# The convolution's second norm one tile further behind, its centring from a residual split in two rounded-fp32 halves

## The edit

The ln4 centring of tile n-1 in step n becomes that of tile n-2, the ln4 variance moves from n-2 to n-3, and so do all the parts of ln4 on other engines. The centring is no longer one fp32 matmul of X, but two F32R matmuls: of x_hi, a rounded copy of the tile made by ScalarE, and of x_lo, the remainder, which GpSimd makes. x_hi and x_lo have one buffer each. A last round of ln4 is added behind the steps.

```diff
--- before.py
+++ after.py
@@ -1398,12 +1398,16 @@
             pad_lo = sbuf(ctx, "pad_lo", [P, 2, HH + 2, PADW], F32R)
             xn3 = sbuf(ctx, "xn3", [P, 2, TW])
             xn4 = sbuf(ctx, "xn4", [P, 2, TW])
+            CENR = sbuf(ctx, "centre_r", [P, P], F32R)
+            x_hi = sbuf(ctx, "x_hi", [P, TW], F32R)
+            x_lo = sbuf(ctx, "x_lo", [P, TW], F32R)
             cps = psum(ctx, "conv_psum", [P, 2, 512])
             ln3 = Norm(ctx, "ln3", 2, 1, depth=1, split=AVGR)
             ln4 = Norm(ctx, "ln4", 2, 1, depth=1, split=AVGR)
             consts, signed, zeroed, pad_hi_done, pad_lo_done, conv_done, x3_done = (
                 sem(ctx, "p5_" + s) for s in ("consts", "signed", "zeroed", "pad_hi", "pad_lo", "conv", "x3"))
-            average_ready = sem(ctx, "p5_average")
+            average_ready, centre_ready = sem(ctx, "p5_average"), sem(ctx, "p5_centre")
+            x_hi_done, x_lo_done = sem(ctx, "p5_x_hi"), sem(ctx, "p5_x_lo")
             stored = [sem(ctx, f"p5_stored{b}") for b in range(2)]
             V = 2 * KT
             LEAD = 3
@@ -1456,17 +1460,20 @@
                         mm.then_inc(conv_done, 1)
 
                     def centre4(n, m):
-                        pe.wait_ge(x3_done, n + 1)
-                        ln4.pe_centre(pe, n, m, tile(X, n))
+                        pe.wait_ge(x_lo_done, n + 1)
+                        wait(pe, ln4.normed, n - 1)
+                        xc = ln4.xc[:, m % 2, 0:TW]
+                        pe.matmul(xc, CENR[:], x_hi[:], start=True, stop=False)
+                        pe.matmul(xc, CENR[:], x_lo[:], start=False, stop=True).then_inc(ln4.centred, 1)
 
                     def step(n, m):
                         if exists(n + LEAD):
                             ln3.pe_centre(pe, n + LEAD, m + LEAD, tile(X, n + LEAD))
                         conv(n, m)
+                        if exists(n - 3):
+                            ln4.pe_var(pe, n - 3, m + 1)
                         if exists(n - 2):
-                            ln4.pe_var(pe, n - 2, m)
-                        if exists(n - 1):
-                            centre4(n - 1, m + 1)
+                            centre4(n - 2, m)
                         if exists(n + LEAD):
                             ln3.pe_var(pe, n + LEAD, m + LEAD)
 
@@ -1477,7 +1484,10 @@
                     ln3.pe_var(pe, LEAD - 1, LEAD - 1)
                     pe.wait_ge(signed, 1)
                     pe.wait_ge(zeroed, 8)
+                    pe.wait_ge(centre_ready, 1)
                     every_step(pe, step)
+                    ln4.pe_var(pe, NT - 3, 1)
+                    centre4(NT - 2, 0)
                     ln4.pe_var(pe, NT - 2, 0)
                     centre4(NT - 1, 1)
                     ln4.pe_var(pe, NT - 1, 1)
@@ -1485,14 +1495,23 @@
                 @block.scalar
                 def _(act):
                     act.activation(AVGR[:], AVG[:], ACT.Copy).then_inc(average_ready, 1)
+                    act.activation(CENR[:], CEN[:], ACT.Copy).then_inc(centre_ready, 1)
+
+                    def split_x(n):
+
+                        act.wait_ge(x3_done, n + 1)
+                        wait(act, ln4.centred, n)
+                        act.activation(x_hi[:], tile(X, n), ACT.Copy).then_inc(x_hi_done, 1)
 
                     def step(n, m):
+                        if exists(n - 2):
+                            split_x(n - 2)
                         if exists(n + LEAD):
                             ln3.act_square(act, n + LEAD, m + LEAD)
+                        if exists(n - 3):
+                            ln4.act_seed(act, n - 3, m + 1, 1)
                         if exists(n - 2):
-                            ln4.act_seed(act, n - 2, m, 1)
-                        if exists(n - 1):
-                            ln4.act_square(act, n - 1, m + 1)
+                            ln4.act_square(act, n - 2, m)
                         if exists(n + LEAD):
                             ln3.act_seed(act, n + LEAD, m + LEAD, 0)
 
@@ -1504,6 +1523,10 @@
                     act.wait_ge(consts, 48)
                     act.activation(cw[:], cwraw[:], ACT.Sign).then_inc(signed, 1)
                     every_step(act, step)
+                    split_x(NT - 2)
+                    ln4.act_seed(act, NT - 3, 1, 1)
+                    ln4.act_square(act, NT - 2, 0)
+                    split_x(NT - 1)
                     ln4.act_seed(act, NT - 2, 0, 1)
                     ln4.act_square(act, NT - 1, 1)
                     ln4.act_seed(act, NT - 1, 1, 1)
@@ -1540,13 +1563,14 @@
                         x = tile(X, n)
                         dve.scalar_tensor_tensor(out=x, in0=cps[:, m % 2, 0:TW], scalar=sf[:, 0:1], in1=x,
                                                  op0=ALU.mult, op1=ALU.add).then_inc(x3_done, 1)
-                        if exists(n - 2):
-                            norm4(n - 2, m)
+                        if exists(n - 3):
+                            norm4(n - 3, m + 1)
 
                     for k in range(LEAD):
                         norm3(k, k)
                     dve.wait_ge(consts, 48)
                     every_step(dve, step)
+                    norm4(NT - 3, 1)
                     norm4(NT - 2, 0)
                     norm4(NT - 1, 1)
 
@@ -1564,18 +1588,29 @@
                         pool.tensor_tensor(pad_lo[inside], rows(xn3[:, m % 2]), pad_hi[inside].bitcast(F32), ALU.subtract)\
                             .then_inc(pad_lo_done, 1)
 
+                    def split_x(n):
+
+                        pool.wait_ge(x_hi_done, n + 1)
+                        wait(pool, ln4.centred, n)
+                        pool.tensor_tensor(x_lo[:], tile(X, n), x_hi[:].bitcast(F32), ALU.subtract).then_inc(x_lo_done, 1)
+
                     def step(n, m):
+                        if exists(n - 2):
+                            split_x(n - 2)
                         if exists(n + LEAD):
                             ln3.pool_square_lo(pool, n + LEAD, m + LEAD)
                         if exists(n - 1) and exists(n + LEAD - 1):
                             lo3(n + LEAD - 1, (m + LEAD - 1) % V)
-                        if exists(n - 1):
-                            ln4.pool_square_lo(pool, n - 1, m + 1)
+                        if exists(n - 2):
+                            ln4.pool_square_lo(pool, n - 2, m)
 
                     for k in range(LEAD):
                         ln3.pool_square_lo(pool, k, k)
                         lo3(k, k)
                     every_step(pool, step)
+                    split_x(NT - 2)
+                    ln4.pool_square_lo(pool, NT - 2, 0)
+                    split_x(NT - 1)
                     ln4.pool_square_lo(pool, NT - 1, 1)
```

## What the kernel has to compute

```python
def _ln_c(v, eps=1e-06):                     # over the channels
    m = jnp.mean(v, axis=1, keepdims=True)
    s = jnp.var(v, axis=1, keepdims=True)
    return (v - m) / jnp.sqrt(s + eps)
...
x = x + _L1_conv_ref(_ln_c(x), L1_conv_weights, L1_conv_real_scaling_factor)
t = _to_tokens(x)                            # _ln_t: the same norm over the 64 channels, eps 1e-5
t = t + _L1_ffn_ref(_ln_t(t), L1_ffn_Wr, ...)
```

## Baseline

| | |
|---|---|
| time, median of 3 runs | 2404.21 us (2403.69 to 2405.23) |
| the profiled execution | 2403.72 us; its span 2401.8 us |
| granted TensorE clock, whole span | 0.936 of full speed |
| 1730 to 1900 us: busy PE, DVE, ACT, POOL | 170.0, 130.5, 109.3, 102.9 of 170 us; granted clock 1.00 |
| 1900 to 2060 us: busy PE, DVE, ACT, POOL | 159.2, 129.0, 104.3, 98.9 of 160 us; granted clock 1.00 |
| first and last start of a convolution matmul (L1454) | 1728.8 and 2066.2 us |
| L193 starts at 1909.33, L194 (its second half) at 1909.53 | 0.20 us from one F32R matmul to the next |

### One profiled run, no edit

How to read it: one execution, slowest core, us unless ns; L and a number is a source line. 1 busy time by engine, 2 the same in 40 slices (tenths; PEclk the granted TensorE clock), 3 DMA queues, 4 the chain that set the end, 5 groups by cost and what they waited for, 6 DMA issues and landing times. The chain is left out here.

```text
span 2401.8 us, 38781 instructions
## 1 busy us (share of the span) xinstructions
PE 2108.8 (88%) x11032; PEld 1052.5 (44%) x11032; DVE 1432.2 (60%) x3127; ACT 1337.8 (56%) x2447; POOL 940.9 (39%) x990
## 2 busy tenths in 40 slices
PE   7878576766899998999999989999699999469996
PEld 3432243443233333555555433333388887323332
DVE  6862268886344444666666444444378778518888
ACT  5650154333455554777777645555366666348875
POOL 3330000005777770111111477777266666202222
PEclk9988799876899999999999999999899999779998
DMA  6663543322654554555555244444001101123331
GB/s 205 209 150 94 112 113 95 96 67 91 163 119 110 135 127 108 140 139 139 139 139 139 66 93 93 93 102 84 11 35 39 39 35 39 35 62 115 110 107 69
DMA packets 171039, 243.63 MB, mean 101 GB/s; under 512 B 55699, under 2 KB 141812, under 8 KB 167732
## 3 DMA queue, kind: packets, MB, share of 16 engines
q1 hardware_dynamic: 148020, 209.72, 34.0%
q0 software_dynamic: 22912, 32.61, 5.7%
HBM read 157.98 MB, written 77.82 MB: 98 GB/s over the span
## 5 line engine op out<-in xcount | busy, mean ns | idle before, releaser
L1273 ACT ACTIVATE hidden<-hidden_psum,b 128x896 f32<-128x896 f32 x384 | 366.2, 1004 | 306.9 <-PE hidden_psum L1143 305.4
L1331 DVE SCALAR_TENSOR_TENSOR weighted<-y_psum,b,w_bc 128x448 f32<-128x448 f32 x192 | 131.3, 684 | 389.5 <-PE y_psum L1158 376.3
L1143 PE MATMUL hidden_psum<-tokens,w 64*128 64x448 f32 x1536 | 345.9, 569 | 15.8 <-DMA b<-in_b 12.5
L1158 PE MATMUL y_psum<-hidden,w 128*64 128x448 f32 x1536 | 332.7, 555 | 2.9 <-DVE weighted L1331 2.9
L169 PE MATMUL ln_xc<-X,centre 128*128 128x448 f32 (+1 forms) x448 | 233.2, 605 | 103.3 <-DVE xn L230 88.4
L209 ACT ACTIVATE ln_r<-ln_var,eps 128x448 f32<-128x448 f32 x224 | 142.3, 635 | 274.2 <-PE ln_var L198 145.9
L512 POOL DMA_INDIRECT scr_sorted<-moved_rows,position x256 | 257.3, 1005 | 77.7 <-issue 72.8
L1062 POOL DMA_INDIRECT moved_rows<-scr_sorted_out,position x256 | 250.3, 978 | 80.0 <-issue 77.4
L1286 ACT ACTIVATE hidden<-hidden_psum,block_weights 128x256 f32<-128x256 f32 x560 | 220.0, 475 | 94.0 <-PE hidden_psum L1207 93.8
L1054 POOL DMA_DIRECT2D scr_sorted_out<-block_rows_out x140 | 75.5, 539 | 376.0 <-DVE block_rows_out L1363 376.0
L1143 PEld LDWEIGHTS hidden_psum<-tokens,w 64*128 64x128 f32 x1536 | 133.8, 188 | 198.9 <-ACT hidden L1273 100.4
(11 more groups left out here) (200 smaller groups left out, 3303.1 us busy)
## 6 DMA issues: line engine op xcount, KB each, us to landing
w_bc<-scr_wtok SPq DMA_DIRECT2D x48, 896.0 KB, 9.6
block_weights<-in_pair_w SPq DMA_DIRECT2D x140, 258.5 KB, 2.8
scr_xn<-xn SPq DMA_DIRECT2D x80, 224.0 KB, 1.9
tokens_plus_y<-scr_xn SPq DMA_DIRECT2D x56, 224.0 KB, 2.6
out<-out_tile SPq DMA_DIRECT2D x56, 224.0 KB, 2.4
X<-in_x SPq DMA_DIRECT2D x6, 1792.0 KB, 9.1
scr_sorted<-zero SPq DMA_DIRECT2D x56, 165.0 KB, 3.3
block_rows<-scr_sorted SPq DMA_DIRECT2D x140, 66.0 KB, 2.5
```

Of the source, the lines that this page charges most:

```text
L1143: mm = pe.matmul(hp[:, s % 2, a, 0:TW], w1[rows_of, s * P:(s + 1) * P], S[rows_of, b, :], start=True, stop=True)
L1158: mm = pe.matmul(yp[C * a:C * a + C, e % 2, 0:TW], w2[:, e, c, :], hs[:, s % (2 * CH0), a, :], start=(c == 0), stop=(c == CH0 - 1))
L1273: act.activation(hs[:, k % (2 * CH0)], hp[:, k % 2, :, 0:TW], ACT.Gelu, bias=b1[:, e, c:c + 1])\
```

## Forecast, written ahead of the run

The prediction took TensorE to bound the stage before, and a loop waiting for GpSimd to swallow the gain after the change. Sum: 2404 + 0 (steady steps) + 4.5 (end) = 2409 us, range 2396 to 2417.

## On the chip

The edit hardly moved the run time (+0.31%).

The changed kernel takes 2411.48 us (median of 17 runs, 2408.88 to 2416.68) where the kernel before takes 2404.61 us in the same runs: a ratio of 1.0031, 95% interval 1.0024 to 1.0039, slower by 6.9 us.

What follows compares the result with a forecast made beforehand.

Steps and rivals of the forecast that it cites:

- TensorE's relief of 0.34 us a tile: ln4 centring on TensorE: two F32R matmuls (0.41 us) replace fp32 (about 0.75), relieving some 0.34 us a step, 19 over 56 tiles.
- A loop through ScalarE and GpSimd: From ln4's variance via x_hi, x_lo, ln3 square: 12.1 us per two steps, 6.07 each against 6.11 before; steady change 0.
- The end costs 4.5 us: At the stage's end one more ln4 round drains, 4.38 us a round, put at 4.5 in the sum.
- The way to the other side: Rival: GpSimd's subtraction takes 1.07 us, loop closes near 5.77; 17 us gained, 4.5 paid, 2392; chance of over 0.2% faster 0.18.

## Review

### Why the forecast was right on the side and near in size, and which step of it was off

The forecast was 2409 us against a measured 2411.5: steady steps unchanged, and one more round of the second norm to be drained at the end. The side was right. That the size is so near is partly luck: in the profiled executions the stage grew by 9.2 us, twice the 4.5 of the forecast, while the medians lie 6.9 us apart.

**The main cause.** The change takes 0.34 us a tile from TensorE, by centring each tile of the residual with two rounded-fp32 matmuls (of x_hi and its remainder x_lo) instead of an fp32 one. But the subtraction that makes x_lo on GpSimd takes all of it away again. It stands in front of the remainder of the ln3 square, in the loop from one variance to the next, and it and VectorE's g (the operation that makes the norm's factor from q and r, both in the core's main memory) shut each other out: g rose from 0.635 to 1.04 us in the mean, and the remainder of a square from 1.37 to 1.47. With x_lo cut to 32 columns, all else left, g is back at 0.634 us and the steady part falls from 341.5 to 326.6 us. With x_lo whole and q moved to PSUM it falls to 331.6. That is 9.9 us for removing g's collisions alone, of which some are not the change's: the remainders of squares waited for g in the kernel before too (1.37 us against 1.16 undisturbed). On top comes a longer end, 18.3 instead of 13.2 us, which the lag brings by itself (18.8 us with the lag alone).

**TensorE's relief of 0.34 us a tile, 19 us in all: right, but hidden.** With the split made one step ahead and the collisions removed, the steady part took 317.9 us, 19.5 less than before, and a step 5.76 us where the forecast gave TensorE 5.77. With the fp32 centring put back into the changed kernel, only 2.1 us of steady time were lost.

**A loop through ScalarE and GpSimd closes at 6.07 us a step: the right loop, but too short, and this is the step that was off.** The middle steps of the changed kernel took 6.23 us in the mean, 6.11 before. The forecast had set 6.07 against 6.11 and called it a change of 0; the steady part grew by 4.1 us. The 6.11 was read from a single step, but rightly: the steps of the kernel before lie at 6.09 to 6.11 us almost without exception. Both parts of the loop were about 0.16 us a step short:

- From ln4's variance through ScalarE and GpSimd to ln3's variance in the next step the forecast gave 7.2 us; it took 7.36 in the mean. It priced x_lo and the remainder behind it at 1.33 us each, a row of the remainder that held a wait for g. They took 1.17 and 1.47, the same sum: the price of x_lo was too high by about what the collisions put on the remainder. That is luck. The forecast saw the subtractions as lengths and did not see that they and VectorE shut each other out.
- From ln3's variance to the next ln4 variance, which holds the convolution, it took over the 4.95 us of the kernel before unchanged. It took 5.11: the convolution now waited for the remainder of the pad, 0.97 us after the variance instead of 0.62, and only half of that was won back in the convolution itself. A wait on this path was put at nothing. It doesn't come from g alone: with x_lo cut, or with q in PSUM, g is short and this wait stays (0.95 and 0.97 us), while the rounded copy of the pad is stretched in its place (0.80 and 1.04 us). Only with the split one step ahead and q in PSUM, where neither is stretched, does it fall, to 0.75.

**The end costs 4.5 us: right in size, for another reason.** 5.1 were measured. The forecast drained the rounds one after another because each x_lo would queue behind the remainder of the square before it. With the lag alone there is no x_lo at all, and the end is 5.6 us longer: it is the lag that adds the round. A round got longer as well, 4.82 us at a granted clock of 0.50, against the 4.38 at a clock of 0.70 that the forecast had read.

**The way to the other side (a subtraction of 1.07 us, 2392 us).** The subtraction does take 1.16 us when nothing disturbs it, so this rival priced it better than the sum did. But at that length the loop in the changed order still closes at 6.04 us a step and the kernel took 2401.6, and there only with the collisions of g removed.

### What to carry to other kernels

Work moved from a full engine to one with idle time is free only if it is outside the loop that sets the step, and if the two engines don't shut each other out; look at both, because here either one alone gave 2401.6 or 2418.4 us, and both together 2387.9. When an operation of one engine becomes longer in the mean though nobody changed it, compare its start and end with what the neighbour engine ran: an end that follows the neighbour's end by a fixed time is a lock and not a slow operation. Take a price of an operation from its shortest undisturbed row. In a loop through several engines, look also for the path whose wait is nothing today: once the engine that bounds the step is relieved, it arrives earlier and may wait there. And take a step from start to start of the same instruction: a whole stretch divided by the number of tiles gave 6.03 us here for steps of 6.11.

### What the runs showed of the hardware

- GpSimd's subtraction of two tiles in the core's main memory and VectorE's operation with both inputs there exclude each other: g took 0.62 us alone and up to 1.59 beside x_lo, ending 0.48 or 0.49 us after it in all 49 cases of the changed kernel; x_lo took 1.16 us undisturbed and up to 1.56, a remainder of a square up to 1.58. The Trainium skill says so in "SBUF — State Buffer", section "Who interferes with whom": a VectorE instruction with two SBUF inputs contends with a GpSimd instruction that reads SBUF, and the later one blocks fully. The traces agree, with the numbers above, but for 0.14 us: g ends that much sooner after x_lo than its own 0.62 us.
- The same operation with one input in PSUM was never stretched: 0.624 us in the mean of 103 and 0.627 at most, with GpSimd busy beside it. The same section of the Trainium skill has this too.
- VectorE's rounded copy from one tile of main memory to another (128x448) takes 0.40 us alone. In the kernel before 51 of 52 started inside a remainder of a square, took 0.57 us in the median and ended 0.25 us after it; with q in PSUM in the changed order the mean was 1.04 and the longest 1.41. So moving one operation out of a collision can move the collision to the next; that this cost part of the gain is likely but not shown by itself, since only a kernel with another order is free of it.
- The granted clock, 1.00 in the steady steps, fell at the end of the stage. With the lag alone it was 0.50, the lower of TensorE's two levels, in both of the last drained rounds, in which TensorE was busy 2.61 of 4.95 us each; in the last full round of the kernel before (4.38 us, busy 1.43) it was 0.70.
- Not tried: q in PSUM in the kernel before. There g was already 0.635 us and TensorE had no gap, so little was to be expected, but its remainders of squares did wait for g (1.37 us against 1.16). What q in PSUM would give there is argued and not measured.
